# Earlier routing, an earlier start of the experts, and shorter decay steps in a fused two-layer attention and expert kernel

## The edit

The two shared experts (0 and 1) are placed in head 0 and the routed ones from head 1 on. `FILLED` has one string for each head and an x for each place that holds a fill: 2, 4, 5, 5, 5, 5, 4 and 3 of them, with one expert left in the tail. The routing's logits and first exponential are put into the opening and all its other steps into head 0, with the turn of the gates in head 0 as well. All four tiles of the second half of the values were in head 0; the first two of them are put into the opening. The decay steps in the opening use fewer, differently cut operations: the sums over earlier tiles are accumulated by matmuls in PSUM, some small operands lie in PSUM, and each of the four masks waits for its own exponential. The normalised tokens are loaded in four transfers where there were two, and the plain copy `xn` is written by ScalarE from PSUM where GpSimd added the two parts.

```diff
+FILLED = ("  x x", " xxxx", "xxxxx", "xxxxx", "xxxxx", "xxxxx", "xxxx ", "xxx  ")
 def fills(h):
-    if h == 1:
-        return [0, None, None, 1, None]
-    if h == 2:
-        return [None, None, 2, 3, 4]
-    return [5 + (h - 3) * SLOTS + s for s in range(SLOTS)] if 3 <= h < HKV else [None] * SLOTS
+    done = sum(there.count("x") for there in FILLED[:h])
+    return [done + FILLED[h][:s].count("x") if FILLED[h][s] == "x" else None for s in range(SLOTS)]
-TAIL = range(LAST_IN + 1, N0)
+TAIL = range(sum(there.count("x") for there in FILLED), N0)
...
 # TensorE
             def decay_sums():
                 pe.wait_ge(logg_ready, 1)
-                pe.matmul(one_ps[:, 0, 0:small], upto[:, :], logg[:, :], start=True, stop=True).then_inc(sums_ready, 1)
-                pe.matmul(one_ps[:, 1, 0:small], ones[:, :], logg[:, :], start=True, stop=True).then_inc(sums_ready, 1)
+                pe.matmul(one_ps[:, 0, 0:small], upto[:, :], logg, start=True, stop=False)
+                for j in range(1, TT):
+                    mm = pe.matmul(one_ps[:, 0, j * HKV:small], ones[:, :], logg[:, 0:small - j * HKV], start=False, stop=(j == TT - 1))
+                mm.then_inc(sums_ready, 1)
...
             values(0, [2])
-            decay_sums()
             project(0, 2)
             values(0, [3])
+            decay_sums()
+            values(1, [0])
             turn_g()
+            values(1, [1])
...
                 if not last:
                     project(h + 1, 1)
+                if h == 0:
+                    pe.wait_ge(qk_ready, 3 + 2)
+                    turn_gates(0, weight0, proj_ps)
+                if not last:
                     project(h + 1, 2)
...
 # VectorE, sum_gates
-                link(dve.memset(before[:, :, :], 0.0))
-                dve.memset(g[:, :], 0.0).then_inc(g_ready, 1)
-                dve.wait_ge(sums_ready, 2)
-                link(dve.tensor_copy(total[:, :, :], one_ps[:, 1, 0:small].rearrange("p (j h) -> p j h", h=HKV)))
-                for j in range(1, TT):
-                    link(dve.tensor_tensor(before[:, j], before[:, j - 1], total[:, j - 1], ALU.add))
...
+                by_tile = one_ps[:, 0, 0:small].rearrange("p (j h) -> p j h", h=HKV)
+                dve.wait_ge(sums_ready, 1)
...
 # VectorE, head 0
+                if h == 0:
+                    route0_scores()
                 a_low(h, 0)
-                if h == 0:
-                    v_low(1, [0])
-                    route0_scores()
                 gate_first(f[0])
                 a_low(h, 1)
-                if h == 1:
-                    route0_roots()
+                if h == 0:
+                    v_low(1, [2])
+                    route0_groups()
                 apply_decay(h, 2)
                 apply_decay(h, 3)
+                if h == 0:
+                    route0_pick()
...
                 apply_decay(h, 4)
+                if h == 0:
+                    route0_experts()
                 refine(h, 0)
...
                 if h == 0:
-                    v_low(1, [2])
-                    route0_pick()
+                    route0_weights()
                 gate_first(f[2])
...
                 low_first(f[2])
+                if h == 0:
+                    route0_roots()
...
+                if h == 0:
+                    copy_gates(0)
                 low_first(f[3])
...
 # GpSimd
             def mask(h):
-                pool.wait_ge(decay_raw, h + 1)
-                for at, width in CHUNKS:
+                for j, (at, width) in enumerate(CHUNKS):
                     there = decay[:, h % 2, at:at + P]
+                    pool.wait_ge(decay_raw, TT * h + j + 1)
...
```

More of the change, by code:

```diff
@@ L37 @@
 SLOTS = 5
+FILLED = ("  x x", " xxxx", "xxxxx", "xxxxx", "xxxxx", "xxxxx", "xxxx ", "xxx  ")
 def fills(h):
-    if h == 1:
-        return [0, None, None, 1, None]
-    if h == 2:
-        return [None, None, 2, 3, 4]
-    return [5 + (h - 3) * SLOTS + s for s in range(SLOTS)] if 3 <= h < HKV else [None] * SLOTS
-LAST_IN = fills(HKV - 1)[-1]
-TAIL = range(LAST_IN + 1, N0)
+    done = sum(there.count("x") for there in FILLED[:h])
+    return [done + FILLED[h][:s].count("x") if FILLED[h][s] == "x" else None for s in range(SLOTS)]
+TAIL = range(sum(there.count("x") for there in FILLED), N0)
 def in_order(h):
@@ L72 @@
 CONSTS = 7
-WARM_UP, WARM_NORM = 10, 14
+WARM_UP, WARM_TURN, WARM_NORM = 10, 6, 14
 AHEAD_W = 3
@@ L242, in program, with dev @@
         inv = area(AT_INV, REP, T)
[L244 to L247, removed]
+        dec = [scratch[:, AT_INV + n * small:AT_INV + (n + 1) * small] for n in range(6)]
+        z, absz, den, ratio, poly, logg = dec
+        u, q2 = (one_ps[:, 1, n * small:(n + 1) * small] for n in range(2))
+        g = area(AT_INV + 6 * small, P)
         x_tok, norm_tok = area(LN_XC, TT, D), area(LN_SQ, TT, D)
         stats, moments = area(LN_RSTD, TT, 6), area(LN_NEWT, TT, 2)
-        dev, dev_fix = (scratch[:, LN_NEWT + n * TT:LN_NEWT + (n + 1) * TT] for n in (2, 3))
+        dev_fix = scratch[:, LN_NEWT + 2 * TT:LN_NEWT + 3 * TT]
+        def dev(n):
+            return ring_ps[:, 2 + n, 0:TT // 2]
         xc, sq, rstd, newt = area(LN_XC, KC, T), area(LN_SQ, KC, T), area(LN_RSTD, T), area(LN_NEWT, T)
@@ L296, in program @@
             "const_filled const_ready cols_loaded rw0_loaded rw1_loaded")
-        tok_loaded = [sem(f"tok_loaded{n}") for n in range(HALVES)]
+        tok_loaded = [sem(f"tok_loaded{n}") for n in range(TT)]
         x_loaded, tok_stats, tok_var, tok_ln, tok_dev, tok_newton, tok_normed, tok_turned = sems(
@@ L304, in program @@
             "mean_ready centred squared_ln var_ready ln_var rstd_raw newton normed xn_hi_ready xn_ready log_ready log_out")
-        absz_ready, u_ready, logg_ready, sums_ready, g_ready, g_turned, g_spread, g_t_ready, g_stored, dec_steps = sems(
-            "absz_ready dec_u_ready logg_ready sums_ready g_ready g_turned g_spread g_t_ready g_stored dec_steps")
+        absz_ready, u_ready, logg_ready, sums_ready, g_filled, g_ready, g_turned, g_spread, g_t_ready, g_stored, dec_steps = sems(
+            "absz_ready dec_u_ready logg_ready sums_ready g_filled g_ready g_turned g_spread g_t_ready g_stored dec_steps")
         rt_logit, rt_score_ready, rt_gates, rt_turned, rt_copied, rt_stored0, rt_stored1, rt_steps, rt_scaled, rt_ln, rt_root = sems(
@@ L381, in load_g @@
             def load_g(h):
-                sp.wait_ge(decay_raw, h)
+                sp.wait_ge(decay_raw, TT * h)
                 sp.dma_start(g_row, g_rows[h:h + 1, :].to_broadcast([P, T])).then_inc(g_loaded, 16)
@@ L413, in walk_experts @@
                         load_w(nxt)
-            for n in range(HALVES):
-                tiles = slice(n * TT // 2, (n + 1) * TT // 2)
-                sp.dma_start(x_tok[:, tiles], a["x_tok"].rearrange("(t p) d -> p t d", p=P)[:, tiles]).then_inc(tok_loaded[n], 16)
+            for t in range(TT):
+                sp.dma_start(x_tok[:, t], a["x_tok"][t * P:(t + 1) * P]).then_inc(tok_loaded[t], 16)
             load_w(0)
@@ L452, in _ @@
                 load_ahead(step + 4)
+                if h == 0:
+                    store_gates(ex0, E0, 1)
+                    load_gates(ex0, 0)
                 load_next_gates(ex0, f[4])
@@ L474, in keep_warm @@
                 for _ in range(n):
-                    pe.matmul(one_ps[:, 1, 0:P], upto[:, :], upto[:, :], start=True, stop=True)
+                    pe.matmul(acc_ps[:, 1, 0:P], upto[:, :], upto[:, :], start=True, stop=True)
             def turn_tokens():
@@ L484, in turn_tokens @@
                     mm.then_inc(tok_turned, 1)
+                    if t % 2:
+                        keep_warm(WARM_TURN)
             def layernorm():
@@ L543, in project @@
                     after(pe, out_added, KC * (h - 1))
-                    if h == 2:
-                        pe.wait_ge(rt_copied, 1)
+                if h == 1 and turn == 2:
+                    pe.wait_ge(rt_copied, 1)
                 for k in range(KC):
@@ L575, in norm @@
                 if i == 0:
-                    pe.wait_ge(decay_raw, 1)
+                    pe.wait_ge(decay_raw, TT)
                 after(pe, fixed, 3 * (i - 1) + 2)
@@ L616, in decay_sums @@
                 pe.wait_ge(logg_ready, 1)
-                pe.matmul(one_ps[:, 0, 0:small], upto[:, :], logg[:, :], start=True, stop=True).then_inc(sums_ready, 1)
-                pe.matmul(one_ps[:, 1, 0:small], ones[:, :], logg[:, :], start=True, stop=True).then_inc(sums_ready, 1)
+                pe.matmul(one_ps[:, 0, 0:small], upto[:, :], logg, start=True, stop=False)
+                for j in range(1, TT):
+                    mm = pe.matmul(one_ps[:, 0, j * HKV:small], ones[:, :], logg[:, 0:small - j * HKV], start=False, stop=(j == TT - 1))
+                mm.then_inc(sums_ready, 1)
             def turn_g():
+                pe.wait_ge(g_ready, 1)
+                pe.matmul(norm_ps, ones[:, :], g_diag, start=True, stop=True).then_inc(g_spread, 1)
```

(109 more changed lines are left out.)

15 lines of the change are left out of this document (removed).

## The computation

```python
# first layer, xn = layernorm(x): per head (16 query heads, 8 key heads)
log_g = log_sigmoid(6.906768 + xn @ Wg)          # [T, 8]
G     = cumsum(log_g, axis=tokens)
a     = where(causal, (q @ k.T * d**-0.5) ** 2 * exp(G[t] - G[s]), 0)
y     = (a @ v) / (sum(a) + 1e-6);  s = y @ Wc + bc
# experts: 32 routed and 2 shared
sc    = sigmoid(xn @ Wr.T + br)                   # 8 groups of 4; best 4 groups by their top 2
idx   = top_k(sc inside the best groups, 6);  w = 2.5 * sc[idx] / sum(sc[idx])
out   = sum_e w[e] * relu(xn @ W1[e].T)**2 @ W2[e].T + shared
x     = x + s * silu(out)
```

## The kernel as it stood

| | |
|---|---|
| median of 3 runs | 451.87 us (449.88 to 452.04) |
| profiled execution, its own time | 451.98 us |
| its span on the slowest core | 450.3 us |
| busy: PE, DVE, ACT, POOL | 384.0, 274.2, 237.5, 138.3 us |
| matmul instructions | 1707 |
| HBM traffic | 39.40 MB read, 0.64 MB written |
| largest share of the chain that ended last | PE, 72% |

### Its profile

The page is one execution under the profiler, slowest core; times in us unless marked ns, Lnnn a source line. Parts: engine busy times, 40 slices in busy tenths (PEclk is TensorE's granted clock), DMA queues, the critical chain, the costliest instruction groups (busy, mean ns, idle before and its releaser), DMA issues.

```text
span 450.3 us, 5046 instructions; the slowest of 8 cores (442.9 to 450.3 us)
## 1 busy us (share of the span) xinstructions
PE 384.0 (85%) x1707; PEld 308.6 (69%) x1707; DVE 274.2 (61%) x490; ACT 237.5 (53%) x431; POOL 138.3 (31%) x133
## 2 busy tenths in 40 slices
PE   4976748568597997998998898899989999999994
PEld 4754636346476885885786786777867868888883
DVE  5674565653654765765766667577547696744434
ACT  3525252543445657567576486575645854454432
POOL 3602130131005124224224224222420236645451
PEclk9866877677879999999999999999999999999998
DMA  5403120002202322421421540432330217463401
GB/s 159 128 1 131 35 71 0 23 27 79 89 1 82 116 95 96 138 106 54 145 94 25 174 141 14 151 95 69 120 105 0 71 38 234 142 204 125 161 1 47
DMA packets 17498, 40.38 MB, mean 90 GB/s; under 512 B 2528, under 2 KB 3264, under 8 KB 17472
## 3 DMA queue, kind: packets, MB, share of 16 engines
q1 hardware_dynamic: 17472, 40.05, 27.8%
HBM read 39.40 MB, written 0.64 MB: 89 GB/s over the span
## 4 chain that ended last, share of the span: by engine, by line
PE 72%; DVE 16%; ACT 8%; issue 3%; DMA 1%; POOL 0%; SPq 0%; DVEq 0%
PE ring_ps L120 15%; PE ring_ps L122 13%; PE ring_ps L121 13%; PE acc_ps L120 6%; PE acc_ps L121 5%; PE acc_ps L122 5%; PE one_ps L582 3%; PE one_ps L581 2%; PE one_ps L120 2%; PE one_ps L121 2%; PE one_ps L122 2%; DVE qk_lo L1245 1%; DVE xn L1289 1%; ACT qk_hi L862 1%; DMA scratch<-in_x_tok 1%
## 5 line engine op out<-in xcount | busy, mean ns | idle before, releaser
L1510 POOL TENSOR_TENSOR w_lo<-w_raw,w_hi 128x512 fp32r<-128x512 f32 (+1 forms) x59 | 89.5, 1521 | 154.4 <-ACT w_hi L802 154.4
L120 PE MATMUL ring_ps<-xn_hi,w_hi 128*128 128x512 f32 (+1 forms) x208 | 84.9, 408 | 19.8 <-DVE qk_lo L1245 14.9
L122 PE MATMUL ring_ps<-xn_hi,w_lo 128*128 128x512 f32 (+1 forms) x208 | 82.7, 398 | 0.0
L121 PE MATMUL ring_ps<-xn_lo,w_hi 128*128 128x512 f32 (+1 forms) x208 | 82.6, 397 | 0.0
L120 PEld LDWEIGHTS ring_ps<-xn_hi,w_hi 128*128 128x128 f32 x208 | 40.3, 194 | 33.1 <-DVE qk_lo L1245 18.8
L867 ACT ACTIVATE a_hi<-ring_ps 128x512 fp32r<-128x512 f32 (+2 forms) x48 | 25.2, 525 | 57.4 <-DVE ring_ps L1256 57.4
L802 ACT ACTIVATE w_hi<-w_raw 128x512 fp32r<-128x512 f32 (+1 forms) x69 | 48.9, 709 | 3.0 <-DMA w_raw<-in_w_e 2.2
L122 PEld LDWEIGHTS ring_ps<-xn_hi,w_lo 128*128 128x128 f32 x208 | 40.5, 195 | 8.8
L121 PEld LDWEIGHTS ring_ps<-xn_lo,w_hi 128*128 128x128 f32 x208 | 40.6, 195 | 7.0
L1526 POOL TENSOR_SCALAR_AFFINE_SELECT scratch<-scratch 128x128 f32<-128x128 f32 x32 | 8.2, 292 | 100.6 <-ACT scratch L856 100.6
L120 PE MATMUL ring_ps<-qk_hi 128*128 128x512 f32 (+2 forms) x48 | 20.2, 420 | 21.6 <-DVE a_lo L1261 21.0
(11 more groups left out here) (234 smaller groups left out, 867.7 us busy)
## 6 DMA issues: line engine op xcount, KB each, us to landing
scratch<-gates SPq DMA_DIRECT2D x24, 512.0 KB, 4.5
w_raw<-in_w_e SPq DMA_DIRECT2D x34, 256.0 KB, 2.6
w_raw<-in_w_e SPq DMA_DIRECT2D x20, 384.0 KB, 3.3
w_raw<-in_w_qk SPq DMA_DIRECT2D x8, 384.0 KB, 3.7
wc_raw<-in_w_c SPq DMA_DIRECT2D x8, 256.0 KB, 2.9
scratch<-g_rows SPq DMA_DIRECT2D x7, 256.0 KB, 3.6
w_raw<-in_w_v SPq DMA_DIRECT2D x4, 256.0 KB, 3.9
w_raw<-in_w_mix SPq DMA_DIRECT2D x3, 256.0 KB, 2.9
```

Source lines behind the costliest of these rows:

```text
L120: pe.matmul(out, w_hi, x_hi, start=first, stop=False)
L121: pe.matmul(out, w_hi, x_lo, start=False, stop=False)
L122: return pe.matmul(out, w_lo, x_hi, start=False, stop=last)
L1510: pool.tensor_tensor(w_lo[:, p % W_SLOTS, 0:width], w_raw[:, p % RAW_SLOTS, 0:width], w_hi[:, p % W_SLOTS, 0:width].bitcast(F32), ALU.subt ...
```

## Measured

Run time went down by 4.4%.

| | before | after |
|---|---|---|
| median | 451.96 us (449.88 to 477.04, 4 runs) | 431.75 us (429.99 to 432.22, 4 runs) |
| ratio | | 0.956, interval 0.9515 to 0.9606 |
| span of the slowest core, its clock | 450.3 us, 0.933 | 430.5 us, 0.969 |
| busy: PE, DVE, ACT, POOL | 384.0, 274.2, 237.5, 138.3 us | 376.0, 275.5, 238.2, 139.5 us |

The kernel is 20 us faster. The 477.04 us, like a 457.70 us further down, is an execution in which the cores of a die ran at a lower clock; the ratios leave it out. TensorE's busy time fell by 8 us though it has 28 more recorded matmuls: more of them run at the upper clock. These are the lines of the page after that answer to the four shown of before.

The account below looks back on a forecast made before the run. TensorE was taken to bound the kernel from head 3 on, chains between engines heads 0 to 2. Sum: 451.9 - 16.5 + 4 - 2 - 1 = 435.4, stated as 437 us, range 430 to 445.

Parts of the forecast that it names:

- Six fills leave the end: Head 7 and tail, also head 6: six fills of 2.8 us move forward, minus 16.5 us where TensorE is the limit.
- plus 4 us for a chain that they no longer cover: Behind the last norm: nothing covers the chain from logarithm to y_hi, 4.2 us in head 0; 4 us given back.
- mostly go into these gaps: Heads 0 to 2: two fills each, 5.5 us at full clock, mostly fit TensorE's idle 14, 13.5 and 7 us.
- The fills keep the clock up in the early heads: Heads 0 to 2, at clocks 0.76, 0.79 and 0.85 before: added fills keep the clock up; no separate size.
- Minus 2 us for heads 0 to 2: Three heads together: value tiles and routing steps leave, VectorE and ScalarE get about 1.6 and 2 us more per fill.
- minus 1 us for the opening: Opening: shorter decay steps stand against two value tiles put in, minus 1 us.
- The routing that leaves head 1: Heads 0 and 1: routing's roots and gate copy leave, counted within the minus 2 us for heads 0 to 2.
- The other side: Early heads stay at half clock, no fill hides: 26 us cost against 12.5 saved, 466 us; chance of slower 0.04.
- The rounding from 435.4 up to 437 us: Whole kernel: the sum 435.4 was stated as 437 us because the estimates for the early heads are soft.

## Afterwards

### Why the prediction had the right direction and range, and where its sum was off

The measured 431.75 us lies in the range of 430 to 445 us, 5 us under the predicted 437 us. The main cause of the gain has two halves of nearly equal size. The first is that six of the experts' fills left the end of the layer, where TensorE is the limit, for heads 0 to 2, where it idled: with only the experts' places put back, the kernel took 441.2 us, so the places give 9.4 us. The second is the rest of the change, above all two value tiles moved from head 0 into the opening: 9.6 us (450.8 us of before to 441.2 us). The times were taken in different sets of runs; by the ratios to the kernel before (0.9775 and 0.956) the places give 2.15% and the rest 2.25%. Of its 15.5 us the forecast gave 12.5 us to the places and 3 us to all else. A fill is the 12 matmuls of one expert. In what follows, a stretch called a head ends at the head's last division of `y`, and its length is the median of the eight cores unless said otherwise; the tail is what stands behind head 7.

- **Six fills leave the end: minus 16.5 us for their matmuls, plus 4 us for a chain that they no longer cover. Right.** Head 7 went from 28.2 to 24.0 us and the tail from 25.5 to 16.6 us, together minus 13.1 us against minus 12.5 forecast. TensorE set the end there, at full clock and 27.4 us busy of 28.2. What was given back, 3.4 us, is the chain from the last norm to the last `y`, 5.0 us in the trace after, partly covered.
- **The same six fills in heads 0 to 2 "mostly go into these gaps": right for the sum, not for head 0.** They hold 16.5 us of matmuls at full clock and cost 4.4 us: with the old places these heads took 36.5, 34.2 and 35.1 us, and with the new ones 40.1, 35.3 and 34.8 us. The one fill in the stretch of head 0 cost 3.6 us of this, and the three added to head 2 nothing. Twelve matmuls alone in the same place of head 0 cost nothing (35.9 us), so it is not TensorE's time that the fill costs there.
- **The fills keep the clock up in the early heads: right for heads 1 and 2, worth time in head 2.** With 72 matmuls of no use in place of the experts taken away, head 2 went from 35.1 to 32.7 us at a clock of 1.00 in place of 0.85, and the kernel from 441.2 to 437.2 us. Heads 0 and 1 gained 0.6 and 0.4 us. The Trainium skill, "TensorE: Matmul & The Clock Gate", section "Part 1: The HAM clock gate", says that the default state of the clock is throttled and that activity releases it. By that rule, work added to an idle TensorE can pay, and the granted clock of head 2, 0.85 without the matmuls and 1.00 with them, agrees.
- **Minus 2 us for heads 0 to 2, which lose value tiles and routing and get the experts' steps, and minus 1 us for the opening: the failed step.** It is a term of the wrong size. On the slowest cores the three heads went from 115.8 to 110.5 us and the opening from 35.3 to 32.8 us, 7.8 us in place of 3. The forecast let the value tiles leave head 0 without a price for them. With the value tiles back in head 0 and the experts at their old places, the kernel took 445.9 us in place of 441.2 us, with head 0 at 41.9 us in place of 36.5 us and the opening at 30.2 us in place of 30.3 us. Two tiles are free in the opening, where TensorE otherwise waited 2.0 us for the decay steps, and lay on the path of head 0, where in the trace of before the six matmuls of a tile took about 0.43 us each, the lower clock.
- **The routing that leaves head 1, counted as a gain: refuted as a gain by itself.** Put back, with the experts at their old places, it made head 1 longer by 3.2 us and head 0 shorter by 4.5 us, and the whole took 440.0 us against 441.2 us, which can't be told apart. What it does is to have the gates ready early (copied at 65.7 us in place of 85.8 us), which the four experts in head 1 need by the order of the code.
- **The other side, 466 us with nothing hidden and half the clock: it did not come.** Head 1 ran at a clock of 0.95 and head 2 at 1.00, and nearly three quarters of the fills' time was hidden. Head 0 did stay low, at 0.75, and there the fill was not hidden.

The rounding from 435.4 up to 437 us went the wrong way as well. Of the 9.6 us outside the places, 4.7 us are the value tiles. About 5 us are left, and no run divides them: with the tiles back, the opening was 2.7 us shorter than before the change, head 0 1.5 us longer and head 1 2.7 us shorter. The decay steps, the four loads and the copy by ScalarE were not tried one by one. The change also runs 12 small matmuls in the opening; without them the kernel took 433.7 us, and the intervals overlap.

### What to carry to other kernels

Price work by the stretch in which it stands: a fill of 12 matmuls was worth 2.2 us in a stretch that TensorE bounds (13.1 us for six) and cost 0.7 us on average in ones bound by a chain between engines (4.4 us for six, of which a single one in head 0 cost 3.6 us). A small operation that can run while an engine waits for an earlier chain is worth moving there, even when that stretch looks full. Here the value tiles cost nothing in the opening and about 5 us in head 0, where they passed through three engines at the lower clock. Moving the routing from one such stretch to another gave nothing by itself (440.0 against 441.2 us); it lets other work move.

### What the runs showed of the hardware that was not expected

72 matmuls of 512 columns whose product is not used made the kernel with the experts' old places 4.0 us faster (441.2 to 437.2 us), by lifting the granted clock in head 2 from 0.85 to 1.00 (35.1 to 32.7 us). And a head with five experts at a clock of 1.00 takes 34.8 us, no longer than the same head with two at 0.85 (35.2 us). The end of head 7 can cost clock too, but not on every core: on one core of the kernel after the tail ran at 0.91 and took 18.2 us, on the other seven at 1.00 in 16.6 us. Without the 12 small matmuls in the opening it was so on three cores (18.0 to 18.2 us). In the runs with the old places the tail ran at 1.00 on all cores. What decides it was not found.
